# Identity products on TensorE ahead of its waits in the two attention stages of a decoder

**Trace summary.** How to read it: one execution, slowest core, us unless ns; L and a number is a source line. 1 busy time by engine, 2 the same in 40 slices (tenths; PEclk the granted TensorE clock), 3 DMA queues, 4 the chain that set the end, 5 groups by cost and what they waited for, 6 DMA issues and landing times. The chain is left out here.

```text
span 2302.5 us, 26545 instructions
## 1 busy us (share of the span) xinstructions
PE 1963.2 (85%) x9860; PEld 1428.3 (62%) x9860; DVE 1457.0 (63%) x3232; ACT 842.1 (37%) x1348; POOL 157.4 (7%) x147
## 2 busy tenths in 40 slices
PE   6988888798995888998989999899998974777786
PEld 4868777455553557586675866757577572455464
DVE  3667666223222577867778677776867764767666
ACT  2434434111111544344543535444354421333342
POOL 2011010100002000000000000000000002012010
PEclk8989899899996889999999999999999986777787
DMA  3000000500002120302102011030211102000000
GB/s 134 6 14 10 6 5 3 196 0 9 1 0 82 36 47 10 56 20 47 38 15 52 29 37 38 15 70 10 37 38 35 30 1 73 7 12 15 7 5 5
DMA packets 132528, 72.14 MB, mean 31 GB/s; under 512 B 109808, under 2 KB 122672, under 8 KB 131408
## 3 DMA queue, kind: packets, MB, share of 16 engines
q1 hardware_dynamic: 132400, 70.44, 11.8%
HBM read 57.13 MB, written 13.11 MB: 31 GB/s over the span
## 5 line engine op out<-in xcount | busy, mean ns | idle before, releaser
L1286 PE MATMUL c_bank<-c_Y,c_NP 128*128 128x128 f32 x1536 | 179.5, 277 | 20.9 <-ACT c_Y L1439 20.9
L1286 PEld LDWEIGHTS c_bank<-c_Y,c_NP 128*128 128x128 f32 x1536 | 174.9, 192 | 26.5 <-issue 26.5
L1604 DVE TENSOR_TENSOR c_Y<-c_V,c_bank 128x512 f32<-128x512 f32 x192 | 131.9, 687 | 85.9 <-PE c_bank L1286 85.9
L1542 DVE SCALAR_TENSOR_TENSOR c_cv<-c_pad,c_wcqk,c_cv 128x1024 f32<-128x1024 f32 x96 | 122.3, 1280 | 9.5 <-ACT c_cv L1416 8.7
L1210 PE MATMUL c_bank<-c_xT,c_wqk 128*128 128x512 f32 x256 | 118.5, 607 | 9.1 <-ACT c_zs L1435 5.5
L1542 DVE SCALAR_TENSOR_TENSOR c_cv<-c_pad,c_wcv,c_cv 128x1024 f32<-128x1024 f32 x96 | 122.5, 1283 | 4.9 <-ACT c_cv L1416 2.3
L1579 DVE SCALAR_TENSOR_TENSOR c_NP<-c_NP,c_cj,c_bank 128x256 f32<-128x256 f32 x256 | 104.8, 476 | 29.0 <-ACT c_NP L1445 29.0
L1278 PE MATMUL c_bank<-c_NP,c_Tb 128*128 128x256 f32 x512 | 122.1, 397 | 0.0
L1362 PE MATMUL c_bank<-c_wout,c_yT 128*128 128x256 f32 x512 | 121.7, 384 | 0.0
L1210 PE MATMUL c_bank<-c_xT,c_wv 128*128 128x512 f32 x256 | 111.9, 595 | 3.6 <-DVE c_acc L1632 3.6
L1167 POOL TENSOR_TENSOR c_V<-c_Y 128x512 f32<-128x512 f32 x32 | 39.9, 1247 | 1095.8 <-ACT c_Y L1439 1095.8
(11 more groups left out here) (406 smaller groups left out, 3922.3 us busy)
## 6 DMA issues: line engine op xcount, KB each, us to landing
b_wup<-b_in_wup SPq DMA_DIRECT2D x4, 1280.0 KB, 13.8
c_wqk<-c_in_wqk SPq DMA_DIRECT2D x9, 512.0 KB, 3.1
c_wv<-c_in_wv SPq DMA_DIRECT2D x8, 512.0 KB, 3.2
c_wz<-c_in_wz SPq DMA_DIRECT2D x8, 512.0 KB, 4.6
c_wout<-c_in_wout SPq DMA_DIRECT2D x8, 512.0 KB, 3.4
diagonal_blocks<-c_NP SPq DMA_DIRECT2D x64, 64.0 KB, 2.0
c_A<-diagonal_blocks SPq DMA_DIRECT2D x8, 512.0 KB, 3.6
c_NP<-no_blocks SPq DMA_DIRECT2D x32, 128.0 KB, 4.5
```

What stands on the lines that cost most here:

```text
L1286: last = pe.matmul(banks[n % 4][:, b * P:(b + 1) * P], lhsT(h, 4 * q + b), rhs(h, 4 * q + b), start=True, stop=True)
L1542: dve.scalar_tensor_tensor(cv[:, m % 2], pad[:, m % 2, :, t:t + S], w, cv[:, m % 2], ALU.mult, ALU.add)\
L1604: dve.tensor_tensor(rr(Y, h, q), rr(V, h, q), four(banks[n % 4][:, :]), ALU.subtract).then_inc(s["y_ready"], 1)
```

**Old kernel.**

| what | value |
|---|---|
| profiled execution | 2304.39 us, span 2302.5 us |
| TensorE busy | 1963.2 us (85%), 9860 matmul records |
| VectorE busy | 1457.0 us (63%) |
| ScalarE, GpSimd busy | 842.1 us (37%), 157.4 us (7%) |
| mean granted TensorE clock over the span | 0.905 |
| granted clock, 115 to 173 us and 230 to 280 us (first stage) | 0.82 and 0.81 |
| granted clock, 2020 to 2080 us and 2140 to 2200 us (last stage) | 0.73 and 0.77 |
| TensorE busy, 2020 to 2080 us | 44.47 of 60 us |

**Computes.**

```python
# self-attention: 16 heads of 16, 4 key/value heads, rope, causal
scores = jnp.einsum('bhqd,bhkd->bhqk', q, k)
scores = jnp.where(causal[None, None], -jnp.inf, scores)
attn = jax.nn.softmax(scores / jnp.sqrt(jnp.asarray(HEAD_DIM, x.dtype)), axis=-1)
ctx = jnp.einsum('bhqk,bhkd->bhqd', attn, v)
...
return ctx @ Wo + bo          # x = layernorm(x + this)
# cross-attention with a latent of 64 and a band of 9 keys, then a second layernorm
scores = (jnp.einsum('bhqd,bkhd->bhqk', q_nope, k_nope) + jnp.einsum('bhqr,bkr->bhqk', q_rope, k_rope)) * scale
scores = jnp.where(good[:, None, :, :], scores, NEG)
attn = jax.nn.softmax(scores, axis=-1)
out = jnp.einsum('bhqk,bkhd->bqhd', attn, v).reshape(b, lq, H * HD)
return out @ W_o
```

**Modification.** A helper issues a number of matmuls that multiply the identity by the identity shown twice (256 columns, f32) into the first half of a PSUM bank; nothing reads the result, and the next use of the bank overwrites it. Calls stand ahead of waits of TensorE in the two stages: per round of the first stage 18 matmuls (11, 5, 2), and 5 once before the rounds; per round of the last stage 37 (4 and 3 in the second quantized projection, 4 and 7 before the query's transposes, 11, 5 and 3 in lane 0). That makes 225 matmuls in all. Two calls have a wait of their own, so that the bank they write has been read; one wait moves up.

```diff
+def keep_busy(pe, times, bank, ident):
+
+    for _ in range(times):
+        pe.matmul(bank[:, 0:2 * P].rearrange("p (a n) -> p a n", a=2), ident, spread(ident, 2), start=True, stop=True)
...
             last.then_inc(products_ready, 1)
+            pe.wait_ge(consts, 1)
+            keep_busy(pe, 5, lanes[0].O, ident[:, :])
             pe.wait_ge(weights, 16 * (len(shapes) - len(factors)))
-            pe.wait_ge(consts, 1)
             pe.wait_ge(products_copied, 6)
...
             def lane_program(i, L, more):
 
+                if L.n == 0:
+                    if i:
+                        pe.wait_ge(L.ln2.step, at(i - 1, L.ln2.DVE_STEPS, 1))
+                    keep_busy(pe, 11, L.T, ident[:, :])
                 pe.wait_ge(L.kr_ready, at(i, 2, 2))
...
+                if L.n == 0:
+                    keep_busy(pe, 5, L.S, ident[:, :])
                 pe.wait_ge(L.ln1.done, i + 1)
...
+                if L.n == 0:
+                    keep_busy(pe, 2, L.O, ident[:, :])
                 pe.wait_ge(L.seg_step, at(i, 4, 4))
...
             def project8(i, L, n, out):
 
                 yield
+                if n:
+                    keep_busy(pe, (4, 3)[L.n], L.S, ident[:, :])
                 pe.wait_ge(L.xquant.done, at(i, 2, n + 1))
...
                 yield from project8(i, L, 0, L.M[:, D:2 * D])
                 yield
+                if i:
+                    pe.wait_ge(L.self_att.o_done, at(i - 1, QUADS, QUADS))
+                keep_busy(pe, (4, 7)[L.n], L.O, ident[:, :])
                 pe.wait_ge(L.yb_ready, at(i, 2, 1))
...
+                if L.n == 0:
+                    keep_busy(pe, 11, L.S, ident[:, :])
                 pe.wait_ge(L.ln1.done, i + 1)
...
+                if L.n == 0:
+                    keep_busy(pe, 5, L.S, ident[:, :])
                 pe.wait_ge(L.krep_ready, i + 1)
...
+                if L.n == 0:
+                    keep_busy(pe, 3, L.S, ident[:, :])
                 pe.wait_ge(L.vaug2_ready, i + 1)
                 pe.wait_ge(L.qT2_ready, i + 1)
```

**Outcome.** The edit saved 1.0% of the run time.

The change took the kernel from 2304.41 us (median of four runs) to 2278.91 us (four runs): 25.5 us less, ratio 0.9895, 95% interval 0.9876 to 0.9913. The forecast was 2276 us, in a range of 2260 to 2294 us.

What follows compares the result with a forecast made beforehand. TensorE was taken to bound both attention stages, pausing for VectorE and restarting at half pace. Four restarts a round over four rounds at 2 us make 32 us, less a quarter about 25 us: 2276 us, range 2260 to 2294.

Steps and rivals of the forecast that it cites:

- That a restart runs at half pace and that fillers undo it: Both attention stages: after a pause TensorE works at 1.2 against 2.4 GHz, losing about 2 us per restart; fillers prevent this.
- That fillers at the high clock fit the pauses: Both stages: eleven fillers take 4.7 to 5.5 us against pauses near 5.6 us; five take 2.2 to 2.5 against 2.85.
- the forecast's 0.45 us apiece: Filler matmuls of 256 f32 columns at the fast clock: near 0.45 us each with overlap; two take 1.03 us.
- its upper bound for eleven, 5.5 us: Eleven fillers at the fast clock: 4.7 to 5.5 us, set against a pause of 5.6 us ahead of L1956.
- Four restarts a round at 2 us each, 32 us less a quarter: Both stages, four rounds: restarts ahead of L1956, L1933, L442 and L461 give 32 us, cut to about 25 us.
- the prediction took off a part for VectorE: Last stage: the wait for VectorE behind L1956's products swallows part of the projections, one reason for taking off a quarter.
- The rival of the prediction: Fillers starting at low clock cost about 0.9 us each; with half of 225 slow, pauses overrun: 2311 us; slower: 0.08.

**Why the prediction was right, and where its sum was mis-sized.**

The main cause: the fillers hold TensorE's granted clock at 2.4 GHz through pauses of 2 to 6 us (or, in a round in which it was low when they began, bring it back), so that the work behind a pause runs at twice the speed, and where TensorE sets the pace behind that pause the time is won. Of 225 fillers, the 44 ahead of the query's transposes in the last stage, alone, took the kernel from 2303.8 to 2292.65 us; 25 in the first stage, alone (5 before its rounds, 5 a round ahead of the transposes of the first layernorm's output), to 2292.87 us. Added up, the two medians make 22.1 of the 25.5 us that all 225 bring; each gain is known to some 3 us either way, and no run has only these 69. That it is the clock, and not a fuller instruction stream, a run with 16-column fillers at the same places showed. Ahead of the first layernorm's transposes they filled the pause as well, but the clock fell to 0.50 behind them, and the stretch to cross-attention's scores took 15.79 us, as before the change (15.88), instead of 14.39. Ahead of the first stage's self-attention they occupied TensorE 5.16 us (the wide ones 5.02 us), the clock behind them was 0.55 instead of 1.00, and the scores took 1.91 us instead of 1.02.

Point by point:

- That a restart runs at half pace and that fillers undo it: right. The granted clock over the 4 us behind the pause went from 0.50 to 1.00, the mask product from 1.92 to 1.03 us. The Trainium skill, "TensorE: Matmul & The Clock Gate", section "What's actually happening", says the same: the low clock is the default and activity lifts it, with 1.2 and 2.4 GHz as the two states; the rows of this restart agree. That the pause is what lowers the clock was only part of it: in the second round of the kernel before it stood at 0.50 from 160 us on, while TensorE still worked on the output projection, 5 us ahead of the pause in front of the first layernorm's transposes.
- That fillers at the high clock fit the pauses: right for most. Eleven took 4.9 to 5.0 us in pauses of 5.6 us, near the forecast's 0.45 us apiece (its upper bound for eleven, 5.5 us, should be 5.7 by its own row of 1.03 us for two). It was wrong for the four ahead of the quantized output: they began at the end of the value products, at a clock of 0.51, took 3.65 us in a pause of 2.29 us, and cost that stretch 1.04 us.
- Four restarts a round at 2 us each, 32 us less a quarter: the total came out, its parts did not, and that it met the measured 25.5 us is in part luck. Measured a round: ahead of cross-attention in the last stage 2.0 us at the restart itself, as forecast, and 1.1 us more because the value products at its end, 4.2 to 4.3 us in three of four rounds before, all took about 2.75 us; 1.0 us of that was lost again in the overfilled pause behind it. Ahead of the layernorm's transposes in the first stage 1.9 us. Ahead of the first stage's self-attention 0.2 us, ahead of the choice of a head in the last stage 0.2 us. So two of the four restarts gave almost nothing. The balance came from places that the sum didn't have: the start of the first stage (1.8 us, once), the quantized output's projection (0.7 us a round), the last stage's context (0.7 us a round), and a single slow round of the first stage's cross-attention (1.5 us).
- Why the first of the two, self-attention in the first stage, gave nothing: TensorE's slow first scores lay under a wait for VectorE. When they became fast, TensorE waited 0.97 us for the other lane's key, and lane 0's second scores came 3.55 us after its first instead of 3.82.
- Why the second, the choice of a head, gave nothing: the prediction took off a part for VectorE, but more was lost than that. The clock did not stay up: 1.9 us behind the filled pause, with TensorE at work, it fell to 0.51, and lane 0's projections took 3.66 us, no less than before (3.4 to 3.8 us). The heads' keys were still ready earlier (lane 1's 11.1 us after the transposes, 12.4 before), but the 5 fillers held back lane 0's transpose of its key, GpSimd then multiplied for both lanes at once (3.80 us), and VectorE's two clipping operations beside it took 1.78 and 1.87 us, where before only the first was long (2.03 and 0.29 us); the first row maximum came 17.92 us after the transposes, as before (17.90). With the 8 fillers around the choice of a head left out it came after 16.96 us, but self-attention then started at the low clock, and the time was the same (2280.64 us). The Trainium skill, "SBUF — State Buffer", section "SBUF: two separate sides", says that the port pair that VectorE and GpSimd share goes to one of them for a whole instruction, and the other blocks, where VectorE's instruction runs in a mode that takes two ports or has two inputs in SBUF; the long operations beside GpSimd's 3.80 us fit that. No run here separates the port from other causes.
- The rival of the prediction, fillers at the low clock that overrun their pauses: real, but in the change as made at one call only, the four ahead of the quantized output. Its price showed where 16-column fillers lost the clock: 9.41 us for those of one call in a pause of 5.6 us, the kernel at 2322.0 us, 0.77% slower than before the change.

**What to carry to other kernels.**

A pause of TensorE can cost twice, once as a wait and again as slow work behind it; look for shapes that take twice their usual time after an idle entry in the timeline. Ask of each such restart what ends next behind it: if it is TensorE, or a chain through it, fill the pause ahead of it, and if another engine's chain runs beside it, leave it. Begin a filler where the granted clock is still high, or leave it room for twice its time; let it end before the pause does, and look whether it holds back a small transfer that a third engine starts from.

**What the runs showed of the hardware.**

The granted clock fell without any pause. TensorE had worked without a gap from 2018 to 2042 us, the last 2.6 us on value products of 17 columns, and the next 3.5 us ran at 0.51. In the kernel before it was at 0.50 from 2061 us on, inside the last value products of cross-attention, and TensorE had worked without a gap since 2036 us. The 16-column fillers filled 9.27 us without a gap, and the clock stayed at 0.50. It rose inside fillers too: in the second round of the first stage five of 256 columns began at 161.41 us with the clock at 0.50, and from 162 us on it was 1.00. What decides the moment of a fall in busy work, no run here shows. A busy TensorE in the records is thus not a sign of a high clock; the clock row of the stretch has to be read beside it.
